# A four-layer graph network: pooling layers multiply all weight blocks after the chunks, bias by a bf16 matmul, and new strip groups in the first aggregation

## The edit

- The upper two weight blocks are multiplied in the tail, straight before the lower two, into the same PSUM bank. `product_before` (TensorE), `set_aside` (VectorE) and their semaphores are gone, and so is the multiplication with the identity.
- The bias is added by one bf16 matmul of a matrix of ones with `bias_b`, whose rows 0 to 2 hold the three bf16 parts of the bias; the preparation adds its bias in this way too (before: an fp32 matmul with `row0`). VectorE builds `bias_b` ahead of the first aggregation, 28 small operations and one copy.
- `GROUPS0` ends in tiles 21 | 22 | 23, 24 where it ended in 21, 22 | 23 | 24.
- The preparation's loop is written in another form, its order of turning back and multiplying by strips is the same as before.

```diff
-GROUPS0 = [range(0, 5), range(5, 10), range(10, 14), range(14, 18), range(18, 21), range(21, 23), range(23, 24), range(24, NT)]
+GROUPS0 = [range(0, 5), range(5, 10), range(10, 14), range(14, 18), range(18, 21), range(21, 22), range(22, 23), range(23, NT)]
...
+            link(v.tensor_copy(ones_b[:, :], ones[:, :]))
+            for n, name in enumerate(BIASES):
+                row, left_over = rows[name][0][:, :], h_rest[:, 0, :]
+                one_of, parts = h_parts[:, 0, :, :], bias_b[:, n, :]
+                link(v.tensor_copy(one_of[:, 0, :], row))
+                link(v.tensor_tensor(left_over, row, one_of[:, 0, :], ALU.subtract))
+                link(v.tensor_copy(one_of[:, 1, :], left_over))
+                v.tensor_tensor(one_of[:, 2, :], left_over, one_of[:, 1, :], ALU.subtract)
+                link(v.tensor_scalar(parts, one_of[:, 0, :], ident[:, 0:1], None, ALU.mult))
+                link(v.scalar_tensor_tensor(out=parts, in0=one_of[:, 1, :], scalar=ident[:, 1:2], in1=parts, op0=ALU.mult, op1=ALU.add))
+                link(v.scalar_tensor_tensor(out=parts, in0=one_of[:, 2, :], scalar=ident[:, 2:3], in1=parts, op0=ALU.mult, op1=ALU.add))
+            v.sem_inc(bias_ready, 1)
...
-            def set_aside(l, t):
-
-                v.wait_ge(pg_ready, l * NT + t + 1)
-                v.tensor_tensor(xT[:, :, t * P:(t + 1) * P], halves(bank[6][:, 0:D]), halves(rows[f"bm{l + 1}"][0][:, :]), ALU.add
-                                ).then_inc(pg_free, 1)
...
-                    if i - 3 in TURNED:
-                        set_aside(l, TURNED[i - 3])
...
-                        product(c - 1, "prep", [(nodes(xT, c - 1, j, f), Wps[:, f, :]) for f in range(FH)]
-                                + [(row0[:, :], rows["bp"][0][:, :])], j)
...
+                    product(c, "prep", [(nodes(xT, c, j, f), Wps[:, f, :]) for f in range(FH)] + [(ones_b[:, :], bias_b[:, 0, :])], j)
...
-            def product_before(l, t, Wm):
-
-                u = l * NT + t
-                if u:
-                    pe.wait_ge(pg_free, u)
-                if l:
-                    pe.wait_ge(xt_free, u - NT + 1)
-                for f in range(FH):
-                    last = pe.matmul(bank[6][:, 0:D], xT[:, f, t * P:(t + 1) * P], Wm[:, f, :], start=f == 0, stop=f == FH - 1)
-                last.then_inc(pg_ready, 1)
...
-                    if i - 2 in TURNED:
-                        product_before(l, TURNED[i - 2], Wm)
...
-                        pe.wait_ge(pg_free, NT * (l + 1))
+                        if l:
+                            pe.wait_ge(xt_free, NT * l)
                         pe.wait_ge(chunk_free, NCHUNK * (l + 1))
                     else:
                         pe.wait_ge(zp_free, n - 1)
-                    pe.matmul(out.rearrange("p (h n) -> p h n", h=FH), ident[:, :], xT[:, :, t * P:(t + 1) * P], start=True, stop=False)
+                    for f in range(FH):
+                        pe.matmul(out, xT[:, f, t * P:(t + 1) * P], Wm[:, f, :], start=f == 0, stop=False)
+                    pe.matmul(out, ones_b[:, :], bias_b[:, l + 1, :], start=False, stop=False)
```

More of the change, by code:

```diff
@@ L216, in build @@
         reach_i = sb("reach_i", [1, BLOCKS + 1], I32)
+        BIASES = ("bp", "bm1", "bm2", "bm3")
+        bias_b, ones_b = sb("bias_b", [P, len(BIASES), D], BF16), sb("ones_b", [P, P], BF16)
         ident, ones = sb("ident", [P, P]), sb("ones", [P, P])
@@ L329, in build @@
         slow_in, slow = sem("slow_in"), sem("slow")
-        small_ready, w0_in = sem("small_ready"), sem("w0_in")
+        small_ready, bias_ready = sem("small_ready"), sem("bias_ready")
         hi_ready, split_ready, lo_ready = sem("hi_ready"), sem("split_ready"), sem("lo_ready")
@@ L358, in build @@
         zp_ready, zp_free = sem("zp_ready"), sem("zp_free")
-        pg_ready, pg_free = sem("pg_ready"), sem("pg_free")
         x_done = sem("x_done")
@@ L493, in _ @@
                     sp.dma_start(XA[0:N - full * P, full, :], x[full * P:N, :]).then_inc(x_in, 16)
-                    sp.dma_start(W0s[:, :, :], weights[0][1]).then_inc(w0_in, 16)
+                    sp.dma_start(W0s[:, :, :], weights[0][1]).then_inc(x_in, 16)
                     sp.wait_ge(fills_ready, 2)
@@ L728, in take_list @@
                 pool.wait_ge(il_zeroed, 16 * 4)
+                pool.wait_ge(bias_ready, 1)
                 pool.dma_start(listF[:, :], bass.AP(tensor=IL.tensor, offset=IL.offset + CELLS, ap=[[T, P], [1, T + 2]])
@@ L1133, in _ @@
             v.wait_ge(weights_in, 16 * N_WEIGHT_LOADS)
-            v.wait_ge(x_in, 32)
+            v.wait_ge(x_in, 48)
             v.wait_ge(il_zeroed, 16 * 4)
+            link(v.tensor_copy(ones_b[:, :], ones[:, :]))
[10 more added lines that the diff above has]
+            v.sem_inc(bias_ready, 1)
             for g in range(len(GROUPS0)):
@@ L1702, in turn_x0 @@
                 else:
-                    pe.wait_ge(x_in, 32)
+                    pe.wait_ge(x_in, 48)
                 for f in range(FH):
@@ L1708, in multiply_x0 @@
             def multiply_x0(t):
-                if t == 0:
-                    pe.wait_ge(w0_in, 16)
                 pe.wait_ge(x_kept, 2 * t + 1)
@@ L1864, in _, with turn_back @@
             pe.wait_ge(whole_ready, 1)
[L1865 to L1872, removed]
-                        for f in range(FH):
[L1874 to L1881, removed]
-                        product(c - 1, "prep", [(nodes(xT, c - 1, j, f), Wps[:, f, :]) for f in range(FH)]
-                                + [(row0[:, :], rows["bp"][0][:, :])], j)
+            pe.wait_ge(bias_ready, 1)
+            def turn_back(c):
+                pe.wait_ge(r_ready, NG + c + 1)
+                for j in range(GT):
+                    g = GT * c + j
+                    pe.wait_ge(back_free, max(1, g + (1, -3, -3, -3, -2)[j]))
+                    for f in range(FH):
+                        last = pe.transpose(bank[j % 4][:, f * P:(f + 1) * P], nodes(HT, c, j, f), ident[:, :])
+                    last.then_inc(back_ready, 1)
+            turn_back(0)
+            for c in range(NG):
+                if c + 1 < NG:
+                    turn_back(c + 1)
+                pe.wait_ge(x_ready, NG * XR["L2"] + c + 1)
+                turn(tile_of(XB, c), c, TP["prep"])
+                pe.wait_ge(tp_free, 1 + NT * TP["prep"] + GT * (c + 1))
+                for j in range(GT):
+                    product(c, "prep", [(nodes(xT, c, j, f), Wps[:, f, :]) for f in range(FH)] + [(ones_b[:, :], bias_b[:, 0, :])], j)
             def pick_chunk(l, i):
```

## What the kernel has to compute

```python
h1 = relu(embeddings @ Wp1.T + bp1);  p1 = pool_max(h1, src, dst)
x  = relu(concatenate([embeddings, p1], 1) @ Wm1.T + bm1);  p2 = pool_max(x, src, dst)
y2 = relu(concatenate([x, p2], 1) @ Wm2.T + bm2);  x = layernorm(y2 + x, ln2_g, ln2_b);  p3 = pool_max(x, src, dst)
y3 = relu(concatenate([x, p3], 1) @ Wm3.T + bm3);  x = layernorm(y3 + x, ln3_g, ln3_b)
# and around it: out = layernorm(embeddings + x)
```

## The kernel as it stood

| | before |
|---|---|
| median of three runs | 2310.67 us |
| the profiled execution | 2310.31 us, span 2308.8 us |
| PE, DVE, ACT, POOL busy | 1823.5, 1383.8, 580.1, 1312.3 us |
| mean granted TensorE clock | 0.909 |
| chunk matmuls (L1900), 3600 | 655.2 us busy, 333 ns each, 86.5 us idle before them |
| running maximum (L1275), 456 | 436.6 us busy, 970 ns each |
| running max over gathered rows (L1287), 408 | 195.0 us busy, 478 ns each |
| strips' adds of the first aggregation (L1030), 35 | 52.1 us busy, 266.5 us idle before them |

### Its profile

One profiled execution on the slowest core, in us unless ns is written; L12 is line 12 of the kernel. 1 busy time (PEld: TensorE's weight loads), 2 busy tenths in 40 slices (PEclk: granted clock), 3 DMA queues, 4 the chain that ended last, 5 costly groups with the idle time before them and its releaser, 6 DMA issues. The chain is left out here.

```text
span 2308.8 us, 30225 instructions
## 1 busy us (share of the span) xinstructions
PE 1823.5 (79%) x9970; PEld 1381.3 (60%) x9970; DVE 1383.8 (60%) x2516; ACT 580.1 (25%) x1195; POOL 1312.3 (57%) x1300
## 2 busy tenths in 40 slices
PE   4307874778799998899977778779999898898894
PEld 3206764667789987888855445435765356564363
DVE  8991111015644546533454467998379996579995
ACT  1100000000455452455544322222311003111015
POOL 4777777777777777777100234672546723556530
PEclk7757987898899998999987989999999999999997
DMA  8785331324455552555531366896567853567722
GB/s 315 285 299 179 115 109 35 115 86 138 114 158 146 143 149 75 149 142 142 157 97 32 123 230 248 294 336 213 188 217 245 281 177 103 198 236 261 264 63 72
DMA packets 173488, 400.03 MB, mean 173 GB/s; under 512 B 46309, under 2 KB 80150, under 8 KB 169894
## 3 DMA queue, kind: packets, MB, share of 16 engines
q1 hardware_dynamic: 124502, 333.20, 43.0%
q0 software_dynamic: 48848, 65.06, 10.2%
HBM read 268.92 MB, written 129.21 MB: 172 GB/s over the span
## 5 line engine op out<-in xcount | busy, mean ns | idle before, releaser
L1900 PE MATMUL bank<-o_ring,h_parts 126*128 126x392 bf16 x3600 | 655.2, 333 | 86.5 <-DVE XA L1275 51.6
L748 POOL DMA_INDIRECT rings<-pool_in,list_src x408 | 407.2, 998 | 419.9 <-DVE rings L1287 206.3
L1900 PEld LDWEIGHTS bank<-o_ring,h_parts 126*128 126x128 bf16 x3600 | 339.2, 98 | 379.1 <-DVE XA L1275 124.3
L722 POOL DMA_INDIRECT places_and_list<-il_val,il_idx x392 | 435.1, 1110 | 133.3 <-issue 131.3
L1275 DVE TENSOR_TENSOR XA<-bank,XA 128x784 f32<-128x784 f32 x456 | 436.6, 970 | 63.1 <-PE bank L1900 62.6
L663 POOL DMA_INDIRECT adjacency<-total,place_i x392 | 376.8, 961 | 126.3 <-issue 116.2
L1052 DVE TENSOR_TENSOR lo_ring<-a_ring,hi_ring 128x640 fp32r<-128x640 f32 x250 | 204.1, 826 | 264.2 <-ACT x_hi_ring L1478 259.8
L1785 PE MATMUL bank<-xT,a_ring 128*128 128x256 f32 x650 | 158.4, 394 | 161.9 <-DMA a_ring<-adjacency 157.3
L1760 PE MATMUL bank<-hi_ring,x_hi_ring 128*128 128x320 f32 x1000 | 235.1, 317 | 27.2 <-DVE lo_ring L1052 18.6
L1472 ACT ACTIVATE hi_ring<-a_ring 128x640 fp32r<-128x640 f32 x250 | 184.3, 737 | 228.1 <-DMA a_ring<-adjacency 195.7
L1785 PEld LDWEIGHTS bank<-xT,a_ring 128*128 128x128 f32 x650 | 127.3, 198 | 184.1 <-issue 162.1
(11 more groups left out here) (274 smaller groups left out, 1938.8 us busy)
## 6 DMA issues: line engine op xcount, KB each, us to landing
a_ring<-adjacency SPq DMA_DIRECT2D x315, 320.0 KB
running_max<-rings SPq DMA_DIRECT2D x102, 512.0 KB, 3.9
adjacency<-AT SPq DMA_DIRECT2D x25, 1600.0 KB, 5.6
o_ring<-picks SPq DMA_DIRECT2D x50, 784.0 KB, 5.8
o_ring<-places SPq DMA_DIRECT2D x25, 784.0 KB, 8.0
picks<-o_ring SPq DMA_DIRECT2D x25, 784.0 KB, 6.0
a_ring_b<-adjacency SPq DMA_DIRECT2D x60, 320.0 KB, 5.0
h_rows<-pool_in SPq DMA_DIRECT2D x75, 125.0 KB
```

Source lines behind the costliest of these rows:

```text
L722: pool.indirect_dma_start(out=IL, out_offset=bass.IndirectOffsetOnAxis(ap=il_idx[:, t:t + 1], axis=0), in_=il_val[:, t:t + 1], in_offset=N ...
L748: pool.indirect_dma_start(out=g_ring[:, u, :], out_offset=None, in_=H[l], in_offset=bass.IndirectOffsetOnAxis(ap=list_src[:, t:t + 1], axis=0)
L1900: last = pe.matmul(out[o], h_parts[0:ROWS, m % H_SLOTS, part, f * P:(f + 1) * P], o_ring[0:ROWS, m % O_SLOTS, cols[o]], start=part == 0 an ...
```

## Expected

The prediction took three places, each with its own limit: GpSimd's scatter in the first aggregation, TensorE or VectorE in the chunks, TensorE in the first tail. 2311 - 15 - 52 - 4 + 28 = 2268 us, 8 in 10 between 2248 and 2290.

## On the chip

Change in run time: -1.7%.

The kernel after takes 2267.03 us (median of four runs, 2264.28 to 2271.03), the one before 2308.93 us on the same chip (four runs, 2306.12 to 2310.87). The ratio is 0.9827, with a 95% interval of 0.9803 to 0.9851: 42 us faster. The forecast was 2268 us.

A forecast was written before the change was run, and what follows sets the result against it.

The forecast's parts named there:

- The regrouping: End of the first aggregation: with tile 22 alone, the final group's first strip is added near 545 instead of 560.58, 15 us earlier.
- Building the bias parts: Ahead of the first aggregation: the bias parts are built while VectorE is idle, with no cost in the sum.
- The preparation's bias: Preparation stage: the cheaper bias gives 4 us.
- The chunks: Chunk stages of the three layers: 9 + 18.5 + 24.5 = 52 us gained from product, set-aside and waits.
- 13 us in each of the second and third layers: Two-tile groups, TensorE the limit: 15 tiles each lose a product of 0.86 us, 13 us per layer.
- some waits: Chunks: TensorE's waits for set-asides, 8 us allowed in the third layer and 2 in the second.
- The start of the third layer: Third layer's chunks: TensorE waited 11.0 us for set-asides, mostly at the start; 8 us allowed as gain.
- The tails: Tails of the three layers: 0.54 us more per tile, 13.5 us in the first, 7.5 second, 7 third: 28 us.

## Review

### Why the prediction was right

The kernel went from 2308.93 to 2267.03 us; the forecast said 2268 us (2248 to 2290) and a gain. Three parts of the change each gained, as forecast. That the sum, which started from 2311 us, came out within 1 us is partly luck: the preparation gained 3.6 us more than forecast, the chunks 4.7 less, the tails cost 2.1 more, and 2.5 us came from a stretch whose code did not change.

**Main cause.** Taking the upper product and its set-aside away from the chunks shortened the three chunk stages by 47.3 us (8.5, 19.2 and 19.6) and lengthened the three tails by 30.1 us (13.5, 10.8 and 5.8): 17 us net. Regrouping the row tiles gave 14 us, the bf16 bias in the preparation 7.6. With only the old pooling scheme put back, the kernel took 2282.3 us; with only the old groups, 2282.09; with only the fp32 bias in the preparation, 2274.56. These are 15.3, 15.1 and 7.5 us more than after, 37.9 of the 41.9 us that all three gained together; the rest is within the spread of the runs.

**The regrouping, said to give 15 us: right.** The forecast read that TensorE still had row tiles to work through when the last rows were loaded, and then took the last but one as a group of its own. It put the first strip of a final group of two tiles 9 us behind the issue of its loads; it came 8.1 us behind (538.01 to 546.14). With tile 22 alone in its group the final group's first strip is added at 546.14 instead of 560.58 us, and the last strip's add starts 14.4 us earlier. With the old groups back it starts 14.1 us later again. Nothing behind took the gain back: the two aggregations that follow lasted 638.4 us, 640.9 before. Building the bias parts, which the forecast put at nothing, cost nothing: with them and the old groups the last add started at 581.54 us, before at 581.8.

**The preparation's bias, said to give 4 us: right in mechanism, too small.** It measured 7.6 us, and 7.7 us came back with the fp32 matmul, so the rewritten loop did nothing. That is nearly the whole difference of two ways to add a bias, (0.43 - 0.11) x 25 = 8.0 us by starts at full clock: TensorE waits in this stage, but the same time with either bias (the clock there was 0.82 before and 0.79 after). The Trainium skill, "FP8 and Floating Point Precision", section "TensorE Precision Notes", says that true fp32 takes four passes through the array; the starts agree, 0.43 us for an fp32 matmul of 256 columns and 0.11 for the bf16 one.

**The chunks, said to give 52 us: right in size (47.3), partly for the wrong reason.** The forecast put the gain down mostly to TensorE's time, 13 us in each of the second and third layers, and some waits. The product alone, with nothing waiting for it, cost 12.8 and 9.6 us in the groups for which 13 were forecast, 10.7 and 8.0 in those whole layers, and 0.0 in the first layer, where TensorE waits anyway. A VectorE addition alone cost 6.5 us in the three layers, where 10.5 were forecast. Both together without a wait between them cost 29.1 us, and the old scheme cost 49.9. So some 21 us, two fifths, are the joining of the two engines: there was one bank for the product, TensorE could not start the next one before VectorE had read the last, and VectorE's set-aside stood in its queue behind other work. The trace shows 22.2 us of such waits in front of the product. The forecast counted only 10 of them, in the second and third layer. But the 22.2 us are not the 21 us: TensorE waits elsewhere when it doesn't wait there, and with the hand-over it was idle for only 9.5 us more in the three stages. The other 11.4 us are its matmuls taking longer, 730.7 against 719.3 us busy for the same number of them, at a mean granted clock of 0.95, 0.99 and 0.97 against 0.97, 1.00 and 0.99. In the trace of before the two go together: after a wait of 8.26 us the product took 2.07 us where it takes 1.03, at a granted clock of 0.50. That one bank cannot serve both engines at once is stated in the Trainium skill, "PSUM — Partial Sum Buffer", section "PSUM bank collisions raise a hardware error"; no run here shows it.
That the lower clock follows from the waits is argued from such rows and was not tried, and neither was a scheme with two banks for the product. The addition that stood in for the set-aside read SBUF and not PSUM, but it took the same time (415 ns against 414), and VectorE was busy for 694.0 us with it and 695.3 with the set-aside.

**The start of the third layer, said to give 8 us: the step that failed.** TensorE did lose its wait of 8.26 us for a set-aside that stood behind VectorE's first running-max step, which waits for gathered rows. But the next tiles' bf16 parts stand behind the same step. TensorE waits 2.79 us for them, soon after 2.48 us for VectorE's maximum and 1.46 us for ScalarE. Up to the seventh block of 24 chunk matmuls the kernel after is 6.4 us quicker, and four products that are no longer made account for 3.4 of that (4 x 0.86): 3 us are left of the 8. With the smaller cost of product and addition this made the third layer's chunks 19.6 us shorter, where 24.5 were forecast.

**The tails, said to cost 28 us: right (30.1).** The first cost 13.5 us exactly as summed: a tile takes 2.06 us from start to start where it took 1.52, with no gap on TensorE. The bf16 bias matmul, which no row of before shows and the forecast estimated at 0.1 us, took 0.11. The second cost 10.8 where 7.5 were forecast: of 14.1 us more TensorE work only 3.3 fitted into idle time. TensorE waits there once in about every 14 us, before for some 3.05 us each time, now for 1.96. Why no more of the work fits in was not tried; the code gives the products of the tail two banks, so TensorE can't run far ahead. The third cost 5.8 against 7, and that is close by luck: in six traces with the same code this tail took 87.9 to 94.2 us, against 83.8 and 85.1 in two with the old one. About half of the chain of work that ended last there is TensorE's (45% before, 49% after), the rest VectorE's and ScalarE's. TensorE was busy for 54.2 of 89.6 us instead of 45.0 of 83.8, at a mean granted clock of 0.87 instead of 0.79.

### What to carry to other kernels

Work that is filled in beside another stage cost about its busy time where its engine was the limit, and nothing where that engine waited anyway. Its hand-over cost extra in all three layers here: a product with one buffer, whose release stands in another engine's queue behind gathers, lost as much by being joined (20.8 us) as by its matmuls (18.7). To find this, run the work without its consumer, the consumer's work without its producer, and both unjoined. Then compare idle and busy time of the whole stage: the idle time in front of one instruction (22.2 us here) is not what would be saved (9.5 us less idle time, and matmuls that are 11.4 us shorter).
Doing such work later, in a tail that is dense on the same engine, costs its full time there, less what it replaces (0.54 us on each of 25 tiles in the first tail), so compare both stages and not the number of instructions.
Where a loader waits for the last block that can touch a group, set the groups so that all that becomes ready with the same event is in one group and nothing older is left to work through when it comes.

### What the runs showed that I had not expected

25.8 us of product on TensorE in the first layer's chunks left that stage at 291.6 us, within the 291.0 to 291.6 us of three runs without it, while the same product in the second layer cost 10.7 us.

The bf16 matmul of 256 columns shows as 0.27 us in the record but takes 0.11 from its start to the next matmul's; the fp32 products beside it show as 1.03 for four records and take 0.86. In such dense stretches the starts give the cost and the durations overstate it.
